# Vision-transformer block: keys times tokens and the transposes of x in fp32, all large loads on SyncE's queue, the down product centred before it is scaled, and a new order on every engine

## What was changed

Keys times tokens becomes one fp32 product of e_keys and xn, so the halves of the keys and of xn are no longer made, and xn has seven buffers and e_keys five. x is transposed in fp32; ScalarE takes the high half out of PSUM and VectorE subtracts it there for the low half. The loads of wqk, its last rows, the bias rows, wv and wo go from ScalarE's queue to SyncE's, the wait in front of w1 and w2 is gone, and the first load of x has 6 rows where it had 10. The mean is taken off the down product first (center_down), with a factor that doesn't need the variance, and then the product is scaled into the residual. The last block's sums of g take the eighth piece as a second product where VectorE added it. All five lists are in a new order.

```diff
...
+        XR, ER = 7, 5
+        xn = sb("xn", [P, XR, T, D])
...
+        XCH = (6, 10, 18, 26, 34)
...
             def _(sp):
-                first = 0
-                for i, last in enumerate(XCH):
-                    sp.dma_start(xpad[:, first:last, :], x[:, first:last, :]).then_inc(S[f"x_in{i}"], 16)
-                    first = last
-                    if i == 0:
-                        sp.dma_start(proj[:], proj_in).then_inc(S["proj_in"], 16)
-                sp.wait_ge(S["wqk_in"], 32)
+                def load_x(i):
+                    first = XCH[i - 1] if i else 0
+                    sp.dma_start(xpad[:, first:XCH[i], :], x[:, first:XCH[i], :]).then_inc(S[f"x_in{i}"], 16)
+
+                def load_rows(first, last, name):
+                    rows = bc_in[:, first * D:last * D].to_broadcast([P, (last - first) * D])
+                    sp.dma_start(bc[:, first:last, :], rows.rearrange("p (k d) -> p k d", d=D)).then_inc(S[name], 16)
+
+                load_x(0)
+                sp.dma_start(proj[:], proj_in).then_inc(S["proj_in"], 16)
+                load_x(1)
+                load_rows(0, 1, "norm_in")
+                load_x(2)
+                sp.dma_start(wqk_n, wqk_in).then_inc(S["wqk_in"], 16)
+                sp.dma_start(w_last, last_in.to_broadcast([P, 3 * D])).then_inc(S["wqk_in"], 16)
+                load_x(3)
+                load_x(4)
+                load_rows(1, 3, "bc_in")
                 sp.dma_start(w1n, w1_in.rearrange("p h n -> p (h n)")).then_inc(S["w12_in"], 16)
                 sp.dma_start(w2n, w2_in.rearrange("p c d -> p (c d)")).then_inc(S["w12_in"], 16)
+                sp.dma_start(wv[:], wv_in).then_inc(S["wvo_in"], 16)
+                sp.dma_start(wo[:], wo_in).then_inc(S["wvo_in"], 16)
...
-                def transpose_x(a, i):
-
-                    src, ready = ((x_hi, "xhi_done"), (x_lo, "xlo_done"))[i]
-                    pe.wait_ge(S[ready], a + 1)
-                    need(pe, S["xT_out"], 2 * (a - 1) + i + 1)
-                    for h in range(KH):
-                        for t in range(T):
-                            at = h * TOK + t * P
-                            ins = tr(psX16[i][:, at:at + P], src[:, a % XR, t, h * P:(h + 1) * P], ident16[:])
+                def transpose_x(a, h):
+
+                    pe.wait_ge(S["xn_done"], a + 1)
+                    need(pe, S["xTlo_done"], 2 * (a - 1) + h + 1)
+                    for t in range(T):
+                        ins = tr(psX[h][:, t * P:(t + 1) * P], xn[:, a % XR, t, h * P:(h + 1) * P], ident[:])
                     ins.then_inc(S["xT_done"], 1)
...
-                def keys_tokens(a, n):
-
-                    ka, xa = ((k_hi, x_hi), (k_hi, x_lo), (k_lo, x_hi))[n]
-                    if n == 0:
-                        pe.wait_ge(S["khi_done"], 2 * a + 2)
-                    if n == 2:
-                        low, count = low_keys(a)
-                        pe.wait_ge(S[low], count)
-                    for t in range(T):
+                def keys_tokens(a, j):
+
+                    pe.wait_ge(S["k_done"], 2 * a + j + 1)
+                    for t in (2 * j, 2 * j + 1):
                         for h in range(KH):
-                            ins = mm(psM[0][:, h * D:(h + 1) * D], ka[:, a % KR, t, h * P:(h + 1) * P], xa[:, a % XR, t, :],
-                                     start=(a == 0 and n == 0 and t == 0 and h == 0), stop=(a == GA - 1 and n == 2 and t == T - 1), skip_group_check=True)
-                    if n == 2:
+                            ins = mm(psM[0][:, h * D:(h + 1) * D], e_keys[:, a % ER, t, h * P:(h + 1) * P], xn[:, a % XR, t, :],
+                                     start=(a == 0 and t == 0 and h == 0), stop=(a == GA - 1 and t == T - 1), skip_group_check=True)
+                    if j == 1:
                         ins.then_inc(S["m_done"], 1)
...
+                    elif i == 0:
+                        pe.wait_ge(S["g_done"], NC * m + NC)
+                        pe.wait_ge(S["s1_done"], 7 * m + 6)
+                        parts = [s12[:, 0, :], g[:, (NC - 1) % GB, :]]
...
+                conv_bias()
+                project(0)
                 convolve(1, 0)
-                conv_bias()
                 convolve(1, 1)
                 convolve(1, 2)
-                project(0)
                 convolve(1, 3)
...
                 logits(1, 0)
                 logits(1, 1)
+                transpose_x(3, 0)
+                transpose_x(3, 1)
+                logits(2, 0)
                 project(5)
-                transpose_x(2, 1)
-                logits(2, 0)
-                transpose_x(3, 0)
                 logits(2, 1)
-                transpose_x(3, 1)
-                project(6)
-                logits(3, 0)
-                logits(3, 1)
-                project(7)
-                transpose_x(4, 0)
-                transpose_x(4, 1)
                 keys_tokens(0, 0)
                 keys_tokens(0, 1)
-                transpose_x(5, 0)
-                logits(4, 0)
-                logits(4, 1)
-                transpose_x(5, 1)
-                keys_tokens(0, 2)
+                project(6)
+                transpose_x(4, 0)
+                logits(3, 0)
+                transpose_x(4, 1)
+                logits(3, 1)
                 keys_tokens(1, 0)
                 keys_tokens(1, 1)
-                logits(5, 0)
-                keys_tokens(1, 2)
-                logits(5, 1)
+                project(7)
+                logits(4, 0)
+                transpose_x(5, 0)
+                transpose_x(5, 1)
...
-                def take_xT(a, i):
-                    act.wait_ge(S["xT_done"], 2 * a + i + 1)
-                    fn((xT_hi, xT_lo)[i][:, a, :, :], psX16[i].rearrange("p (h n) -> p h n", h=KH), ACT.Copy).then_inc(S["xT_out"], 1)
+                def take_xT(a, h):
+                    act.wait_ge(S["xT_done"], 2 * a + h + 1)
+                    fn(xT_hi[:, a, h, :], psX[h][:], ACT.Copy).then_inc(S["xT_out"], 1)
...
-                def high_keys(i, j):
-                    need(act, S["m_done"], i - KR + 1)
-                    act.wait_ge(S["k_done"], 2 * i + j + 1)
-                    fn(k_hi[:, i % KR, 2 * j:2 * j + 2, :], e_keys[:, i % ER, 2 * j:2 * j + 2, :], ACT.Copy).then_inc(S["khi_done"], 1)
...
-                    act.dma_start(bc[:], bc_in.to_broadcast([P, 3 * D]).rearrange("p (k d) -> p k d", k=3)).then_inc(S["bc_in"], 16)
-                    act.dma_start(wqk_n, wqk_in).then_inc(S["wqk_in"], 16)
-                    act.dma_start(w_last, last_in.to_broadcast([P, 3 * D])).then_inc(S["wqk_in"], 16)
-                    act.dma_start(wv[:], wv_in).then_inc(S["wvo_in"], 16)
-                    act.dma_start(wo[:], wo_in).then_inc(S["wvo_in"], 16)
...
-                def low_x(a):
-                    pool.wait_ge(S["xhi_done"], a + 1)
-                    tt(x_lo[:, a % XR, :, 0:D - 1], xn[:, a % 2, :, 0:D - 1], x_hi[:, a % XR, :, 0:D - 1], ALU.subtract).then_inc(S["xlo_done"], 1)
...
-                def low_keys_out(i, j):
-                    pool.wait_ge(S["khi_done"], 2 * i + j + 1)
-                    part = slice(2 * j, 2 * j + 2)
-                    tt(k_lo[:, i % KR, part, :], e_keys[:, i % ER, part, :], k_hi[:, i % KR, part, :], ALU.subtract).then_inc(S["klo_pool"], 1)
...
-                def high_x(a):
-                    dve.wait_ge(S["xn_done"], a + 1)
-                    need(dve, S["m_done"], a - XR + 1)
-                    copy(x_hi[:, a % XR, :, 0:D - 1], xn[:, a % 2, :, 0:D - 1]).then_inc(S["xhi_done"], 1)
+                def low_xT(a, h):
+                    dve.wait_ge(S["xT_out"], 2 * a + h + 1)
+                    tt(xT_lo[:, a, h, :], psX[h][:], xT_hi[:, a, h, :], ALU.subtract).then_inc(S["xTlo_done"], 1)
...
-                    tt(smF[:, 2, :], smF[:, 0, :], smF[:, 0, :], ALU.mult).then_inc(S["normF_step"], 1)
+                    need(dve, S["rstdF_done"], m)
+                    stt(smF[:, 2, :], smF[:, 0, :], tern_inv[:, 1:2], smF[:, 0, :], ALU.mult, ALU.mult).then_inc(S["normF_step"], 1)
...
-                def coefficients(m):
+                def center_down(m, t):
+                    dve.wait_ge(S["ssum_done"], m + 1)
+                    dve.wait_ge(S["f2_done"], NC * m + NC)
+                    if m:
+                        dve.wait_ge(S["fin_done"], T * (m - 1) + t + 1)
+                    stt(centred[:, t, :], g2w_bc[:], smF[:, 0, t:t + 1], psM[t // 2][:, (t % 2) * D:(t % 2 + 1) * D],
+                        ALU.mult, ALU.add).then_inc(S["u_done"], 1)
+
+                def scale_out(m, t):
+                    dve.wait_ge(S["u_done"], T * m + t + 1)
                     dve.wait_ge(S["rstdF_done"], m + 1)
-                    need(dve, S["fin_done"], T * m)
-                    ts(smF[:, 4, :], smF[:, 3, :], a2c[:], None, ALU.mult)
-                    tt(smF[:, 5, :], smF[:, 3, :], smF[:, 0, :], ALU.mult).then_inc(S["coef_done"], 1)
-
-                def scale_out(m, t):
```

(210 more changed lines are left out.)

477 lines of the change are left out of this document (192 added, 285 removed).

## The program it belongs to

```python
# tokens: x is (4, 64, 64, 64)
y = depthwise_conv3x3(x) + conv_b; y = gelu(y @ proj_w.T + proj_b)          # (4, 4096, 256)
h = y * rsqrt(mean(y * y) + 1e-4) * norm_w
# linear attention, 16 heads of 16, on layernorm(h)
q = softmax(heads(x @ Wq + bq)); k = softmax(heads(x @ Wk + bk)); v = heads(x @ Wv + bv)
d_inv = 1 / (q * k.sum(tokens)).sum(-1); context = k.T @ v
h = h + ((q @ context) * d_inv + q) @ Wo + bo
# feed-forward on layernorm(h), w1 and w2 rounded to three values
g = gelu(layernorm(x) @ ternary(w1).T + b1)                                 # hidden 1024
h = h + layernorm(g) @ ternary(w2).T + b2
```

## The kernel as it stood

| | before |
|---|---|
| time, median of 3 runs | 253.19 us (252.86 to 254.11) |
| profiled execution | 250.53 us, span 248.8 us, slowest core 7, clock 0.932 |
| TensorE, VectorE busy | 208.9 us (84%), 212.9 us (86%) |
| ScalarE, GpSimd busy | 176.2 us (71%), 179.9 us (72%) |
| GpSimd: low half of x, of the keys | 18.3 us, 8 calls; 6.9 us, first 6 calls |
| ScalarE: high half of the keys; the two fp16 transposes taken | 9.6 us; 8.1 and 8.1 us |
| VectorE: high half of x, low half of the keys | 6.7 us; 6.1 us |
| ScalarE, VectorE: a 128x512 block out of PSUM to fp16 (x2) | 0.68 us; 0.74 us |
| TensorE: fp16 transposes of x, all in one run of 8 | 0.45 us |
| TensorE: fp32 transposes of x2 | 32 in 4.5 us |

### One profiled run, no edit

One profiled execution on the slowest core, in us unless ns is written; L12 is line 12 of the kernel. 1 busy time (PEld: TensorE's weight loads), 2 busy tenths in 40 slices (PEclk: granted clock), 3 DMA queues, 4 the chain that ended last, 5 costly groups with the idle time before them and its releaser, 6 DMA issues.

```text
span 248.8 us, 4396 instructions; the slowest of 8 cores (244.3 to 248.8 us)
## 1 busy us (share of the span) xinstructions
PE 208.9 (84%) x1482; PEld 154.9 (62%) x1482; DVE 212.9 (86%) x462; ACT 176.2 (71%) x317; POOL 179.9 (72%) x164
## 2 busy tenths in 40 slices
PE   0399598774959999998899999989999998798890
PEld 0264255453638988887678647866787666554680
DVE  1637999989999999777979899999998999738985
ACT  0643978999799989770832899979886884658600
POOL 5008598978988979995398979998678855756420
PEclk9999979899577999999999999999999999769977
DMA  6957000000000000000000000000200001100013
GB/s 150 189 206 319 0 1 4 0 3 0 0 0 5 0 3 0 0 3 0 3 0 4 0 0 3 0 1 0 71 16 4 0 1 42 46 0 0 0 59 114
DMA packets 4107, 7.75 MB, mean 31 GB/s; under 512 B 498, under 2 KB 2548, under 8 KB 3828
## 3 DMA queue, kind: packets, MB, share of 16 engines
q1 hardware_dynamic: 3216, 5.61, 7.0%
q10 hardware_dynamic: 868, 1.86, 3.0%
HBM read 5.36 MB, written 2.10 MB: 30 GB/s over the span
## 4 chain that ended last, share of the span: by engine, by line
PE 48%; DVE 25%; ACT 10%; issue 7%; POOL 5%; ACTq 3%; DVEq 0%; POOLq 0%
PE psM L361 9%; PE psK L347 8%; PE psP L490 5%; PE psM L500 4%; PE psK L463 4%; PE psM L292 4%; DVE conv L1437 3%; DVE e_keys L1634 3%; PE psP L308 3%; DVE late L1644 3%; PE psP L520 2%; PE psX L325 2%; DVE y L1669 2%; PE psM L347 2%; ACT late L852 2%
## 5 line engine op out<-in xcount | busy, mean ns | idle before, releaser
L1227 POOL TENSOR_TENSOR late<-late,e_keys 128x512 f32<-128x512 f32 x23 | 33.5, 1459 | 15.9 <-ACT e_keys L865 14.3
L852 ACT ACTIVATE late<-psP,b1c,gelu_scale 128x512 f32<-128x512 f32 x32 | 24.4, 777 | 10.4 <-PE psP L490 9.5
L500 PE MATMUL psM<-w2T,x_lo 128*128 128x256 f16 x128 | 30.7, 281 | 1.2 <-issue 1.1
L500 PE MATMUL psM<-w2T,e_keys 128*128 128x256 f16 x128 | 30.6, 282 | 0.0
L1634 DVE SCALAR_TENSOR_TENSOR e_keys<-late,g2c,x_lo 128x512 f16<-128x512 f32 x32 | 28.6, 902 | 0.3 <-ACT x_lo L859 0.3
L347 PE MATMUL psK<-wqk_hi,xT_hi 128*128 128x256 f16 x80 | 23.4, 293 | 3.6 <-ACT xT_lo L793 2.6
L292 PE MATMUL psM<-xpad,q_all 128*128 128x256 f32 (+1 forms) x36 | 15.9, 573 | 10.6 <-ACT q_all L757 10.1
L1644 DVE TENSOR_TENSOR late<-late 128x512 f32<-128x512 f32 x24 | 21.6, 899 | 3.4 <-ACT late L852 3.3
L859 ACT ACTIVATE x_lo<-late,g2c 128x512 f16<-128x512 f32 x29 | 20.7, 723 | 4.4 <-PE psM L500 3.8
L347 PE MATMUL psK<-wqk_lo,xT_hi 128*128 128x256 f16 x80 | 23.4, 292 | 0.0
L347 PE MATMUL psK<-wqk_hi,xT_lo 128*128 128x256 f16 x80 | 23.3, 291 | 0.0
(11 more groups left out here) (196 smaller groups left out, 644.6 us busy)
## 6 DMA issues: line engine op xcount, KB each, us to landing
late<-in_w SPq DMA_DIRECT2D x2, 1024.0 KB, 7.4
out<-y SPq DMA_DIRECT2D x6, 256.0 KB, 2.3
xpad<-in_x SPq DMA_DIRECT2D x3, 264.0 KB, 11.6
late<-in_wqk ACTq DMA_DIRECT2D x1, 512.0 KB, 11.4
out<-y SPq DMA_DIRECT2D x4, 128.0 KB, 1.8
bc<-in_bc ACTq DMA_DIRECT2D x1, 384.0 KB, 9.6
late<-in_last ACTq DMA_DIRECT2D x1, 384.0 KB, 13.0
xpad<-in_x SPq DMA_DIRECT2D x1, 330.0 KB, 4.2
```

The lines of the kernel that those rows point to most:

```text
L500: ins = mm(psM[t // 2][:, (t % 2) * D:(t % 2 + 1) * D], ga[:, c % HB, t * P:(t + 1) * P], w2T[:, c, :], start=(c == 0 and t % 2 == 0 and g ...
L852: fn(g[:, c % GB, :], psP[c % 2][:], ACT.Gelu, scale=gelu_scale[:], bias=b1c[:, c:c + 1]).then_inc(S["g_done"], 1)
L1227: tt(s12[:, 1, :], s12[:, 1, :], sq[:, c % SB, :], ALU.add).then_inc(S["sum_done"], 1)
```

## Forecast, written ahead of the run

Bounds: ScalarE's load issues at the start, VectorE nearly full to 72 us, TensorE full from 74.5 to 114.5 us. Sum: 253.2 - 4 + 3.9 - 1.5 - 1 - 0.7 = 249.9 us, range 245.0 to 256.5.

## Timing with the edit

Change in run time: -3.2%.

The kernel after takes 244.42 us (median of 4 runs, 243.81 to 247.35) where the kernel before takes 253.41 us: the ratio of their executions is 0.9684, with a 95% interval of 0.9637 to 0.9732 (the quotient of the two medians, 0.9645, lies inside it). In some executions the cores of one die run at a lower granted clock and take up to 27 us longer, whatever the kernel, and the medians given here leave these executions out.

What follows compares the result with a forecast made beforehand.

Steps and rivals of the forecast that it cites:

- The price of an fp32 product: Keys times tokens: eight fp32 products at 0.53 us, 4.2 us a group against 2.62; plus 4.2 us behind the last projection.
- The fp32 transposes: TensorE's transposes of x: 0.2 us a group more; one group moves ahead of the last projection, three cost 0.6 more.
- The clock: TensorE's full stretch: with more work ahead of it, it should start nearer full clock; minus 1.5 us.
- The room: Ahead of the last projection: fits two groups of keys; if TensorE finds none, about 260 us (slower in all: 0.19).
- The 4 us at the start: Start: without ScalarE's load issues, diagonals, convolution and the VectorE-bound stretch behind come about 4 us earlier; minus 4 us.
- lighter ScalarE and GpSimd: ScalarE loses 16 us and GpSimd over 25 us, mostly beside the path; shorter hand-overs give minus 1 us.
- The end: End of the kernel: saves one addition of 0.9 us and the coefficients; minus 0.7 us.

## Looking back

### Why the prediction was wrong

**Main cause.** The time fell by 9.0 us (253.41 to 244.42) chiefly because two of the eight groups of keys times tokens are now done ahead of the last projection, in time that TensorE spent idle or at half clock. (The last projection is TensorE's product for the last group of tokens, at 70 us; behind it TensorE is full until the keys' sum is read out.) With these two groups alone moved back behind the last projection, and everything else as in the new kernel, it took 251.70 us, 0.9963 of the kernel before (0.9919 to 1.0008), and the keys' sum came 5.6 us later. That one place is worth some 7 us, 5 to 9 by the intervals, and the rest of the change together changes the time by nothing that is clear of the noise. The prediction knew that two groups move ahead, but it counted this stretch as a loss (plus 3.9 us, less 1.5 for the clock) and the start as the gain (minus 4 us). Both were wrong, so that it called the outcome faster was in part luck.

**The price of an fp32 product: the step that failed most.** The prediction priced keys times tokens at 0.53 us a product (two in 1.06 us, the first ones of a row of fp32 products behind other work) and so 4.2 us a group against 2.62 for three fp16 passes: 13 us more in all, and 3.9 more behind the last projection. It took 3.46 us a group, 0.433 a product. Of such a row of products only the first pair takes 1.06 us. The trace of the kernel before had it already, right behind the row that was used (chain of waits; start, length, what; four instructions are two products):

```profile
127.14 1.06 PE psK L463 x4
128.21 0.11 PE psK L465
128.31 0.87 PE psK L463 x4
129.18 0.11 PE psK L465
129.29 0.86 PE psK L463 x4
```

The chain of waits of the new kernel on core 4 shows the same output product with the same lengths:

```profile
124.48 1.06 PE psK L459 x4
125.54 0.11 PE psK L461
125.65 0.86 PE psK L459 x4
126.51 0.11 PE psK L461
126.62 0.87 PE psK L459 x4
```

The later pairs take 0.86 and 0.87 us. At 0.433 us, six groups behind the last projection are 20.8 us, against 21.0 for eight groups in fp16: minus 0.2 us, not plus 4.2. The page "FP8 and Floating Point Precision" of the Trainium skill (TensorE Precision Notes) says that true FP32 is four passes through the array. By that rule, an estimate from four fp16 passes at the trace's 0.109 us is 0.436 us, and the trace agrees with 0.433.

**The fp32 transposes.** Priced at 0.2 us a group more; they took 0.87 us for eight against 0.90 for the sixteen fp16 ones they replace, so nothing more. One group fewer behind the last projection makes minus 1.0 us.

**The clock: named, too small.** The prediction gave 1.5 us for it. On a typical core of the kernel before, TensorE stood still from 66.4 to 70.4 us and then worked from 70.4 to 76.0 us at a granted clock of 0.50, the lower of its two levels (1.2 GHz), before it came back to 2.4 GHz. 5.6 us of work at half clock are 2.8 us lost. In the new kernel it was 1.00 from 60 us to the keys' sum. The page "TensorE: Matmul & The Clock Gate" of the Trainium skill (What's actually happening) says that the clock follows how busy TensorE has been; the trace agrees, with 0.18 us busy of 4.0 ahead of the slow stretch. Added up, 0.2, 1.0 and 2.8 us make 4.0 us; measured between the last projection and the keys' sum are 4.5 us (42.62 to 38.09), and 0.2 us of the rest is TensorE's idle time there before. The 2.8 us do not hang on the two groups alone: with them moved back, the clock behind the last projection was 1.00 as well, and the slow stretch lay just ahead of it (0.50 from 62 to 64 us, last projection at 67.3). What the two groups do is fill the idle time, so that no slow stretch stands just ahead of the last projection or behind it.

**The room was free, or nearly.** 6.9 us of keys went into the stretch ahead of the last projection, and the last projection starts 0.5 us earlier than before. There the kernel before waited 3.9 us for ScalarE to square a projection and free its PSUM bank, with ScalarE busy for 10.24 of 10.50 us and TensorE for 4.89.

**The 4 us at the start did not arrive.** That ScalarE's load issues held up the diagonals was right. With the new loads alone, TensorE's first convolution product came at 6.6 us where it came at 10.1, and it finished block 2 of the convolution 4.1 us earlier on a core of that run than on one of before. But VectorE's list has the split of the output bias early, the row for it is now issued behind all of x and the weights of the logits, and VectorE stood still for 6.61 us on that core. It began block 2 only 0.5 us earlier as the median of the cores (23.3 to 22.8 us), and the kernel took 0.9952 of the time before (0.9906 to 0.9998). With the split put later in the new kernel, block 2 came 1.3 us earlier and the last projection no earlier (71.6 us, 70.2 without that edit), at 245.2 and 245.5 us. The prediction moved a whole stretch by a gain on one engine, without asking what else the next engine's list waits for.

**No gain from lighter ScalarE and GpSimd alone shows.** The prediction counted 1 us for that. With all the new operations in the old order the kernel took 262.24 us, ratio 1.0398: all eight groups of keys, 6.7 us dearer together, stood behind the last projection, and TensorE idled 5.7 us there. Some of that idle time may come from calls placed by hand. With the new order but the two groups of keys behind it was 251.70 us, so the rest of the order is needed as well to pay for the dearer products; which part of it does so was not tried.

**The end.** Counted at 0.7 us for one addition and the coefficients. From the first up product to the last down product the cores take 101.4 us after and 100.8 before, and from there to the end are 5.7 us on the slowest core before and 5.6 after, so no gain shows.

**What stays open.** In the two traces the median core went from 246.85 to 242.25 us, 4.6 us, and that is where the causes above were read. Over more executions with spans by core it went from 247.8 us (22 executions) to 241.2 (4), so 2.0 us more were not located. The slowest core, which sets the time, went from 250.4 to 242.7: it now lies 1.4 us above the median core where it lay 2.5, which is another 1.1 us. The last 1.3 us are that the kernel before took 253.4 us in the comparison and 252.1 us in those 22 executions. Whether fp16 keys could have used the room is open too: with one such group put ahead of the last projection the old kernel took 258.74 us, ratio 1.0232, since VectorE stood 5.0 us for ScalarE's half of the keys, but the calls had been placed by hand.

### What to carry to other kernels

Price a product by what it takes inside a long row of equals, not by the first of the row. When one operation becomes dearer on the engine that is full later, look for the stretch in which that engine idles, and count the low clock that follows an idle stretch as part of what filling it brings. And when an input comes earlier, look down the next engine's list for the wait that now ends last.

### What the runs showed of the hardware

- A 128x256 product in fp32 takes 0.433 us in a long row at full clock, two instructions of 0.216, four times the 0.109 of one in fp16, with the fp32 weight loads (190 ns each) hidden behind it.
- Eight 128x128 transposes in fp32 (0.87 us) cost as much as sixteen in fp16 (0.90 us), so splitting x behind the transpose is free for TensorE.
- After an idle stretch of 4 us the granted clock was 0.50 for 5.6 us although TensorE was busy for 5.56 of them. Once back at 1.00 it stayed there on all eight cores of the new kernel from 75 to 105 us, with TensorE busy all the time.
- A row of biases issued behind the pieces of x landed 7 to 13 us from issue, and VectorE stood still for it up to 6.1 us in the new kernel (not at all on one core) and 1.4 to 10.0 us with the new loads alone, so little of 4 us won on TensorE was left.
